# A decoder layer on one core: context sums as matmuls, norm chains on VectorE, attention output interleaved with the last queries

### What is the reference?

```python
x = x + attn(layernorm(x))        # 32 query heads, 8 key/value heads, rope, causal softmax, w_o and b_o
x = x + xattn(layernorm(x), ctx)  # matmul of two fake-quantised operands
x = x + ffn(layernorm(x))         # base = x @ W_org.T, plus 8 low-rank experts weighed by a router

q = clip(round(a / s + z), 0, 255); fake_quant(a) = (q - z) * s
```

### What does the change do?

The list of steps puts the output matmuls of batch 0 between the last four query matmuls of batch 1, and the pace before them goes from 0.65 to 0.55. The GpSimd additions of the context pieces are gone: TensorE sums each half by eight matmuls with ones that accumulate. The norm chains of the second and third norms run on VectorE, right behind the statistics. The rounding of the context pieces of batch 0, half of it on GpSimd before, is all on VectorE. The rotation of a query tile is cut into three instructions in three slots, behind that slot's attention maximum; the last four rotations use other buffers. The two transposed halves of a second-norm tile share one PSUM bank and are taken out by one ScalarE instruction instead of two.

```diff
+CHAINS_ON_VECTOR = ((2, 0), (3, 0), (2, 1), (3, 1))
...
-        for g in range(NKV):
+        for g in range(NKV - LATE_ROPES):
             self.whole("q", 1, g, [0], KD, S, 4)
-        self.out(0)
+        self.whole("out", 0, 0, self.TILES, KD, NW, 1)
+        self.whole("q", 1, NKV - LATE_ROPES, [0], KD, S, 4)
+        self.whole("out", 0, 1, self.TILES, KD, NW, 1)
+        for g in range(NKV - LATE_ROPES + 1, NKV):
+            self.whole("q", 1, g, [0], KD, S, 4)
         self.cross(0)
...
-    PACES = [(("out", 0, 0), 0.65), (("down", 0, 0), 1.15), (("out", 1, 0), 1.0)]
+    PACES = [(("out", 0, 0), 0.55), (("down", 0, 0), 1.15), (("out", 1, 0), 1.0)]
...
-                return {"raw": rope_tmp[:, 2 * ROPE_SLOTS - 2 + m % 2, :], "sin": xnorm[:, 1, m % 2 * S:(m % 2 + 1) * S],
-                        "high": high}
+                return {"raw": spare[:, m % 2 * S:(m % 2 + 1) * S], "sin": rope_sin[:, :], "high": high}
...
-    round_on = ["" if kind != "cross" else "vector" if plan.pieces[p]["b"] or p % 2 else "gpsimd"
-                for p, kind in enumerate(kinds)]
+    round_on = ["vector" if kind == "cross" else "" for kind in kinds]
...
+        def norm_scale(engine, ln, wait_ln, which, t):
+            mean, var = mean_var[:, t, 0:1], mean_var[:, t, 1:2]
+            ve, vh, y, tmp, shift_by = (ln_s[:, i, t:t + 1] for i in range(5))
+            guess = ln_i[:, t:t + 1]
+            ln(engine.tensor_scalar(ve, var, EPS, None, ALU.add))
+            ln(engine.tensor_scalar(vh, var, EPS, -0.5, ALU.add, ALU.mult))
+            wait_ln()
+            ln(engine.tensor_scalar(guess, ve.bitcast(I32), -0.5, RSQRT_SEED, ALU.mult, ALU.add))
+            for link in range(3):
+                g = y if link else guess.bitcast(F32)
+                wait_ln()
+                ln(engine.tensor_scalar(tmp, g, g, vh, ALU.mult, ALU.mult))
+                wait_ln()
+                ln(engine.tensor_scalar(y, tmp, 1.5, g, ALU.add, ALU.mult))
+            wait_ln()
+            if which != 2:
+                return engine.tensor_scalar(shift_by, mean, y, -1.0, ALU.mult, ALU.mult)
+            ln(engine.tensor_tensor(y, y, inv_scale[:, 0:1], ALU.mult))
+            wait_ln()
+            ln(engine.tensor_scalar(tmp, mean, y, -1.0, ALU.mult, ALU.mult))
+            wait_ln()
+            return engine.tensor_tensor(shift_by, tmp, quant_sb[:, 1:2], ALU.add)
...
             def sum_context(b, nb):
-                e.wait_ge(g_ctx, (KCTX - 1) * (NN * b + nb + 1))
                 e.wait_ge(v_const, 1)
                 take_misc()
-                engine.matmul(misc_bank[:, :], ones_r[:, :].to_broadcast([P, P]), ctx_add[:, :],
-                              start=True, stop=True).then_inc(t_ctx, 1)
+                for k in range(KCTX):
+                    p = plan.by["cross", b, nb].first_piece + k
+                    e.wait_ge(*piece_done(p))
+                    last = engine.matmul(misc_bank[:, :], ones_r[:, :].to_broadcast([P, P]), slot_hi(p, 0, NW),
+                                         start=k == 0, stop=k == KCTX - 1)
+                last.then_inc(t_ctx, 1)
...
             def norm_stats(which, b, t, half):
...
-                    engine.bn_aggr(mean_var[:, t, :], stats[:, t, :, :]).then_inc(v_stats, 1)
+                    if (which, b) not in CHAINS_ON_VECTOR:
+                        engine.bn_aggr(mean_var[:, t, :], stats[:, t, :, :]).then_inc(v_stats, 1)
+                        return
+                    ln(engine.bn_aggr(mean_var[:, t, :], stats[:, t, :, :]))
+                    wait_ln()
+                    if which == 2:
+                        e.wait_ge(v_const, 3)
+                    norm_scale(engine, ln, wait_ln, which, t).then_inc(v_norm, 1)
...
-                for m in rotate_at.get(j, ()):
-                    rotate(m)
                 if 0 <= u < UNITS:
                     maximum(u)
                 if 0 <= u - 3 < UNITS and probt_on[u - 3] == "vector":
                     take_out_turned(u - 3)
+                for m, part in rotate_at.get(j, ()):
+                    rotate(m, part)
```

More of the change, by code:

```diff
@@ L95, in __init__ @@
         self.whole("down", 0, 0, self.TILES, KD, ER, 1)
-        self.out(1)
+        for nb in range(NN):
+            self.whole("out", 1, nb, self.TILES, KD, NW, 1)
         self.tail_piece = len(self.pieces)
@@ L138, in whole @@
             self.add_tile(g, n)
-    def out(self, b):
-        for nb in range(NN):
-            self.whole("out", b, nb, self.TILES, KD, NW, 1)
     def cross(self, b):
@@ L193, in cut @@
         self.tables = {name: {} for name in (
-            "fetch", "hi", "low", "round", "centre", "add", "stats", "chain", "apply", "second", "third", "turn",
+            "fetch", "hi", "low", "round", "centre", "stats", "chain", "apply", "second", "third", "turn",
             "tokens", "sum", "context", "correct")}
@@ L197, in cut @@
         self.done = {}
-        self.lands, self.fetched, self.made, self.centred, self.added = [0.0] * 8, 8, 8, 8, 8
+        self.lands, self.fetched, self.made, self.centred = [0.0] * 8, 8, 8, 8
         self.norms, self.turned, self.sums = [], [], []
@@ L260, in used_up @@
         piece = self.pieces[p]
-        return piece["kind"] != "cross" or self.past(j, ("add", p - piece["k"] + KCTX - 1), 1)
+        return piece["kind"] != "cross" or self.past(j, ("sum", piece["b"], piece["nb"]), 1)
     def w_free(self, p, j):
@@ L302, in due_pieces @@
                 self.done["piece", p] = j
[L303 to L309, removed]
                 if self.pieces[p]["k"] == KCTX - 1:
                     self.sums.append((self.pieces[p]["b"], self.pieces[p]["nb"], p))
-            self.added += 1
+            self.centred += 1
     def on_vector(self, p):
@@ L332, in due_norms @@
     def due_norms(self, j, now, unit):
-        if self.sums and self.past(j, ("add", self.sums[0][2]), 1, now, 1.3):
+        if self.sums and self.past(j, ("centre", self.sums[0][2]), 1, now, 0.6):
             b, nb, p = self.sums[0]
@@ L393, in due_norms @@
                 halves = norm.setdefault("turn", [])
-                while len(halves) < 2 and self.turn_free(j, now, unit, (which, b) != (3, 0) and (which, b) != (2, 0) and len(halves)):
+                while len(halves) < 2 and self.turn_free(j, now, unit, (which, b) != (3, 0) and len(halves)):
                     half = len(halves)
@@ L488, in decoder_layer @@
         rope_sb = sb("rope_sb", [P, 2, S])
+        rope_sin = sb("rope_sin", [P, S])
         ctx_sum = [rope_sb[:, nb, :] for nb in range(NN)]
-        ctx_add = sb("ctx_add", [P, NW], F32R)
         neg_max = sb("neg_max", [P, MAX_SLOTS])
@@ L615, in decoder_layer @@
         v_stats = sem("v_stats")
+        v_norm = sem("v_norm")
         v_xt = sem("v_xt")
@@ L630, in decoder_layer @@
         g_round = sem("g_round")
-        g_ctx = sem("g_ctx")
         g_attn = sem("g_attn")
@@ L673, in norm_no @@
         def norm_no(which, b, t):
-            return {(1, 0): 0, (1, 1): 4, (2, 0): 8, (3, 0): 12, (2, 1): 16, (3, 1): 20}[which, b] + t
+            order = [(1, 0), (1, 1), (2, 0), (3, 0), (2, 1), (3, 1)]
+            mine = (which, b) in CHAINS_ON_VECTOR
+            return NT * sum((o in CHAINS_ON_VECTOR) == mine for o in order[:order.index((which, b))]) + t
         def turned_no(which, b, t, half):
@@ L714, in decoder_layer @@
             add, high, low, put, load = EARLY_LAGS if m < 3 else ROPE_LAGS
-            rotate_at.setdefault(j, []).append(m)
+            for part in range(3):
+                rotate_at.setdefault(j + part if m >= 3 else j, []).append((m, part))
             rope_add_at.setdefault(plan.after(j, add), []).append(m)
@@ L720, in decoder_layer @@
             loadable[m] = plan.after(j, load)
[L721 to L724, removed]
+        last_job = ROPES - LATE_ROPES - 1
+        x_again_at = {next(j for j, ms in rope_out_at.items() if last_job in ms) + 2: list(range(NT))}
         bias_at = {max(j for j, ts in x_again_at.items() if t in ts) + 4 + 2 * t: t for t in range(NT)}
@@ L797, in sync_program @@
                 for t in x_again_at.get(j, ()):
-                    late = range(ROPES - LATE_ROPES) if t < NT - 1 else range(ROPES)
-                    for m in late[-ROPE_SLOTS:]:
+                    for m in range(last_job + 1 - ROPE_SLOTS, last_job + 1):
                         e.wait_ge(*roped(m))
@@ L821, in store, with turn_bank @@
                              residual[b][:, t, nb * NW:(nb + 1) * NW]).then_inc(d_out[t][nb], 16)
+        def norm_scale(engine, ln, wait_ln, which, t):
[20 more added lines that the diff above has]
+            return engine.tensor_tensor(shift_by, tmp, quant_sb[:, 1:2], ALU.add)
         def own_banks(which, b):
             return (which, b) in ((1, 0), (1, 1), (2, 1), (3, 1))
+        def turn_bank(which, b, t, half):
+            if own_banks(which, b):
+                return probt_bank[t % 2 if which == 2 else half]
+            return misc_bank
```

(89 more changed lines are left out.)

### Where does the old version spend its time?

The page is one execution under the profiler, slowest core; times in us unless marked ns, Lnnn a source line. Parts: engine busy times, 40 slices in busy tenths (PEclk is TensorE's granted clock), DMA queues, the critical chain, the costliest instruction groups (busy, mean ns, idle before and its releaser), DMA issues.

```text
span 800.1 us, 12925 instructions
## 1 busy us (share of the span) xinstructions
PE 689.0 (86%) x4580; PEld 550.6 (69%) x4580; DVE 444.9 (56%) x1075; ACT 429.3 (54%) x1033; POOL 331.9 (41%) x460
## 2 busy tenths in 40 slices
PE   3988699999999899896678787899997658699998
PEld 3887576797777678674455566588775546588886
DVE  4365667767777863574646555544334546833422
ACT  4225467687787675777674555756314642522310
POOL 5247543423433831458653610302725654813300
PEclk9998899999999999998688699999999869799999
DMA  7405855644464642324140322303425324233102
GB/s 271 169 2 181 240 183 149 181 118 128 132 195 146 222 151 77 106 51 128 57 112 14 102 53 50 107 27 107 157 80 185 105 88 136 89 122 106 40 13 93
DMA packets 43824, 93.49 MB, mean 117 GB/s; under 512 B 5488, under 2 KB 5872, under 8 KB 42224
## 3 DMA queue, kind: packets, MB, share of 16 engines
q1 hardware_dynamic: 40176, 76.94, 28.8%
q0 software_dynamic: 3584, 15.73, 8.2%
HBM read 72.72 MB, written 19.92 MB: 116 GB/s over the span
## 4 chain that ended last, share of the span: by engine, by line
PE 59%; DVE 10%; POOL 9%; ACT 9%; issue 7%; DMA 4%; SPq 1%; DVEq 0%; POOLq 0%; ACTq 0%
PE dense L995 39%; PE probt L892 6%; PE score L880 5%; PE pv L907 5%; PE score L995 2%; POOL ctx_add L1557 2%; ACT w_hi L1036 2%; POOL ln_s L1521 2%; ACT prob_all L1078 2%; DVE stats L1265 1%; DVE prob_all L1221 1%; POOL w_lo L1538 1%; POOL prob_all L1569 1%; DVE act_t L1281 1%; ACT act_t L1111 1%
## 5 line engine op out<-in xcount | busy, mean ns | idle before, releaser
L995 PE MATMUL dense<-w_hi,act_t 128*128 128x512 f32 (+1 forms) x684 | 230.6, 401 | 20.0 <-DVE act_t L1281 11.3
L1078 ACT ACTIVATE prob_all<-prob_all,neg_max 128x128 f32<-128x128 f32 (+3 forms) x256 | 142.7, 558 | 101.6 <-DVE neg_max L1221 100.4
L1221 DVE CUSTOM_DVE_ANT_0 prob_all<-score,mask_sb 128x128 f32<-128x128 f32 (+3 forms) x256 | 122.5, 485 | 126.8 <-PE score L880 125.6
L995 PEld LDWEIGHTS dense<-w_hi,act_t 128*128 128x128 f32 x684 | 132.3, 199 | 47.8 <-DVE act_t L1281 10.6
L1538 POOL TENSOR_TENSOR w_lo<-stage,w_hi 128x512 fp32r<-128x512 f32 x55 | 73.5, 1339 | 169.7 <-ACT w_hi L1036 169.5
L995 PE MATMUL dense<-act_t,w_hi 128*128 128x512 f32 x408 | 141.0, 427 | 1.6 <-DVE w_lo L1201 1.0
L995 PE MATMUL dense<-w_lo,act_t 128*128 128x512 f32 (+1 forms) x372 | 137.6, 392 | 4.5 <-DVE w_lo L1211 1.9
L892 PE MATMUL probt<-ident_sb,prob_all 128*128 128x128 f32 x640 | 117.1, 283 | 1.5 <-ACT prob_all L1087 0.8
L880 PE MATMUL score<-k_stack,q_stack 96*128 96x128 f32 (+3 forms) x256 | 93.5, 370 | 20.3 <-DVE neg_max L1221 14.5
L1036 ACT ACTIVATE w_hi<-stage 128x512 fp32r<-128x512 f32 x117 | 71.6, 621 | 48.6 <-PE dense L995 30.3
L892 PEld LDWEIGHTS probt<-ident_sb,prob_all 128*128 128x128 f32 x640 | 82.4, 146 | 17.1 <-issue 3.8
(11 more groups left out here) (147 smaller groups left out, 955.5 us busy)
## 6 DMA issues: line engine op xcount, KB each, us to landing
q_stack<-rope_dram POOLq DMA_DIRECT2D x16, 768.0 KB, 7.4
stage<-in_w_qk SPq DMA_DIRECT2D x40, 256.0 KB, 2.9
rope_dram<-act_t SPq DMA_DIRECT2D x40, 256.0 KB, 3.4
stage<-in_w_o SPq DMA_DIRECT2D x32, 256.0 KB, 3.0
stage<-in_ctx_kv SPq DMA_DIRECT2D x24, 256.0 KB, 2.8
stage<-in_w_org SPq DMA_DIRECT2D x24, 256.0 KB, 2.9
rope_dram<-xres SPq DMA_DIRECT2D x20, 256.0 KB, 3.7
xres<-in_x SPq DMA_DIRECT2D x8, 512.0 KB, 5.2
```

What stands on the lines that cost most here:

```text
L995: last = engine.matmul(dst, lhs, rhs, start=(k == 0 and c == 0), stop=(k == g.kts - 1 and c == len(pairs) - 1))
L1078: engine.activation(prob[:, u % P_SLOTS, 0:length], prob[:, u % P_SLOTS, 0:length], ACT.Exp, bias=neg_max[:, m:m + 1], scale=-1.0, accum_o ...
L1221: engine.tensor_tensor_reduce(prob[:, u % P_SLOTS, 0:length], score_bank[u % 2][:, 0:length], mask_sb[:, S - length:S], -1.0, HIGHEST, ALU ...
```

### How fast was the old version?

| | before |
|---|---|
| time, median of 3 runs | 800.24 us |
| profiled execution | 801.94 us, span 800.1 us |
| mean granted TensorE clock | 0.938 |
| TensorE busy (matmul) | 689.0 us (86%) |
| VectorE busy | 444.9 us (56%) |
| ScalarE busy | 429.3 us (54%) |
| GpSimd busy | 331.9 us (41%) |
| chain that ended last | PE 59%, DVE 10%, POOL 9%, ACT 9%, issue 7%, DMA 4% |

### What happened to the run time?

The kernel now needs 1.2% more time.

The changed kernel takes 809.06 us (median of 10 runs, 806.01 to 810.35) against 798.53 us for the kernel before beside it: ratio 1.0121, 95% interval 1.0103 to 1.0139. It is slower by 1.2%, about 10 us. The profiled execution took 809.5 us, span 807.7 us, at a mean granted clock of 0.94 (0.938 before).

The account below looks back on a forecast made before the run. TensorE was taken to bound the kernel up to about 340 us, and norms, quantisation and batch 0's context to set the pace in the middle. 13 + 10 - 6 + 3 = 20 us gained gave 780 us, range 762 to 799.

Parts of the forecast that it names:

- they gain the handoff and GpSimd's queue: Norm chains moved to VectorE: no shorter there, but saving the handoff and the wait in GpSimd's queue, 3 us gained.
- about 48 us: Norm chains on VectorE: the time sixteen chains of 10 or 12 instructions were expected to occupy it.
- The rival: VectorE's order: each chain, about 3 us, delays maxima and evacuations; 828 us if all showed, 808 if over half; slower 0.15.
- Queries moved into the idle time of the middle: From 300 to 500 us: four query matmuls of batch 1 partly fill TensorE's 39.5 idle us, 13 us gained.
- Context sums on TensorE: After attention: 10 us back from the 15.6 us wait for GpSimd's additions, less 6 us for 28 added matmuls.

### Why was the prediction wrong?

The forecast was 780 us, faster by 20; the kernel took 809.06, slower by 10 against 798.53 beside it. The **main cause** is the move of the norm chains from GpSimd to VectorE: with that move alone undone the changed kernel took 780.82 us, and with unused copies of the chains put back on VectorE 813.04 us.

*The step that failed: "they gain the handoff and GpSimd's queue. I call this 3 us gained".* The forecast saw that the chains occupy VectorE, "about 48 us", "in order ahead of evacuations and maxima", but its sum puts this occupation at nothing, for which it gives no reason, and counts only the advantage. The occupation was put a sixth too high: the chains' instructions fill 35.3 us of VectorE, 40.9 with the short gaps between them. It cost 32 us: by so much the unused copies on VectorE lengthened the kernel whose chains run on GpSimd. The move as a whole lost 28 to 29. It shows best where the third norms of batch 1 run, with four of the sixteen chains. In 36 us there VectorE was busy for 29.8 (83%) already in the kernel before, against 56% over the whole span. In the changed kernel it waited 0.5 us in that stretch, and each chain pushed the next product's take-out by 2.4 us (5.37 us for a tile instead of 2.97). Moving the chains of batch 0 alone, which run beside attention, cost 13 us, though VectorE was not full there.

*The 3 us themselves may stand.* A chain of 12 instructions takes 2.7 us on VectorE, against 4.6 in a chain of the same kind on GpSimd. The changed kernel and the one with the unused copies occupy VectorE the same way; the first has its norms from VectorE and took 809.06 us, the second has them from GpSimd and took 813.04, some 4 us more, at the edge of the noise. The forecast took the chains for no shorter, since it set 0.27 us for an instruction with two scalars read from tiles on VectorE against 0.26 for one with a single such scalar on GpSimd; form by form the times are 0.27 against 0.34 us and 0.21 against 0.26.

*The rival was the true case.* "Each chain, about 3 us in VectorE's order, holds up the maxima and evacuations" was named with "808 us if somewhat over half did" show. Of 40.9 us, 28 showed. Slower was given a chance of 15 in 100, too little, since the trace of before already had VectorE's take-outs and token parts in the chain that ended last behind attention. That the 808 us lie so near the 809.06 is partly luck: they set the loss against 20 us gained, and the rest of the change did gain about 19, but as 28 less 9 of the order, not as the forecast's sum.

*Queries moved into the idle time of the middle, 13 us gained: wrong sign.* The interleaved order, with its pace and its buffers, costs 10 us (9 with the chains on GpSimd). Dense steps run strictly in the order of the list. With the chains on GpSimd in both kernels, the interleaved order against the old one, the output matmuls of batch 0 began to be taken out at 277.5 us instead of 291.7, but the context product behind them at 396.6 instead of 384.9, as three query tiles had been put between, and the first output tile of batch 1 came at 577.2 us instead of 569.1. Attention's last score came 2.5 us sooner for it. From 300 to 500 us TensorE gained only 3.2 us of work (169.2 us busy against 166.0), and from 100 to 300 it lost 5.1 (191.0 against 196.1). The milestones show the later context product; that the idle time belonged to a chain of dependent norms, whose next link is delayed by what fills it, is a reading that was not tested by itself, and order, pace and buffers were not taken apart.

*Context sums on TensorE, 10 us back and 6 us paid: right in kind, too small.* The sums alone took the kernel before to 787.16 us, about 13 us gained. The stretch behind attention shrank by 13.9 us (216.5 to 202.6), nearly the whole wait of 15.6 us that the trace had shown. The added matmuls, 0.39 to 0.79 us each, seem to have fallen almost wholly into TensorE's idle time, since the 6 us set aside for them don't show.

*What the forecast left out.* With the chains back on GpSimd and the old order, the kernel took 771.69 us, 28 us less than the kernel before. About 15 us of that come neither from the sums nor from chains or order, but from among the rotations cut into three slots behind the maximum, the rounding on VectorE and the merged take-out. In that kernel TensorE is busy for 99.6 of the 100 us from 100 to 200, against 94.4 before, and the first output tile of batch 0 is taken out at 291.7 us, against 299.8 with the sums alone. Up to then the only one of the three at work is the rotation (the first rounding starts at 329.7 us, the first merged take-out at 353.8), which suggests it for some 8 of the 15 us. The lead grows to 13.3 us by the first output tile of batch 1 (569.1 against 582.4); none of the three was run alone, so the rest stays open.

So the total: 28 us gained by sums, rotations, rounding and take-out, 28 to 29 lost to the chains and 9 to 10 to the order.

### What carries over to other kernels?

Before moving small dependent instructions onto an engine, look at its waits in the very stretch where they will run, not at its busy share of the span: VectorE, at 56% of the span, was busy for 83% of the 36 us around the third norms before anything was moved there. In such a stretch the price was the full time of the moved instructions, 2.4 us for each chain, and a chain of one-column instructions is as dear as whole tiles. A less full stretch is no free place either: 8 chains beside attention, 20.4 us of VectorE, cost 13 us. Here the slower engine with less to do was the better place, even if the result came 2 us later.

The Trainium skill says in "Perfetto Trace Analysis", section "Optimizing GPSIMD Operations", to prefer other engines to GpSimd where possible; these runs disagree, as the same chains cost 28 us more on VectorE. Its section "Optimizing Scalar/DVE Operations" says that when VectorE is saturated it may make sense to offload some work, even to GpSimd, though between those two it might not help; here it helped, with 780.82 us against 809.06.

### What did the hardware show?

One-column instructions cost far more than their one column: 0.14 to 0.27 us on VectorE, where the take-out of 512 columns takes 0.74 us. Twelve of them with their waits took 2.72 us, longer than three take-outs. The Trainium skill's page "VectorE: DVE Perf Modes", in its section on the TRN2 errata, says that operations on SBUF pay a fixed cost per instruction; the trace agrees in kind, with 144 to 273 ns for one column.

GpSimd's one-column instructions were only about a quarter longer (0.34 against 0.27 us, 0.26 against 0.21), so nothing in the single instruction tells which engine should have them. The place in the order did.
